# Gathers that start by the transposes of the same block, transposes two k-tiles ahead of products, and a block's end taken bank by bank

## The chip, the cores and the metric

One Trainium2 chip, one of its cores. The metric is the device time of one execution in microseconds (us), median over several runs. The engines are TensorE (PE in the profile, its weight loads PEld), VectorE (DVE), ScalarE (ACT), GpSimd (POOL) and SyncE (SP), each with its own instruction stream; they meet only in semaphores.

## What is computed

A recommendation model on 2048 samples. 26 categorical features each pick a row from a table of 12500 rows (a weight of the first order and a vector of 64), 13 continuous features scale a weight and a vector of their own. From these come a sum of first order, a factorisation term and a network of two hidden layers with batch normalisation over all samples:

```python
E = jnp.concatenate([emb_cat, emb_cont], axis=1)          # 2048 x 39 x 64
s = jnp.sum(E, axis=1)
fm_second = 0.5 * jnp.sum(s * s - jnp.sum(E * E, axis=1), axis=1)
h = jax.nn.relu(_batchnorm(deep @ W1 + b1, g1, be1))      # 2496 -> 1024
h = jax.nn.relu(_batchnorm(h @ W2 + b2, g2, be2))         # 1024 -> 512
deep_out = (h @ W3 + b3)[:, 0]
out_pos = jax.nn.sigmoid(bias + fm_first + fm_second + deep_out)[:, None]
```

Layer 1 can't be normalised before all 2048 samples have been through it, so layer 2 starts after the last product of layer 1.

## The kernel before

The samples are taken in 8 blocks of 256 (two tiles of 128 samples). In a block the 26 categorical features are 13 **slots** of two features each: `k` counts the slots, which are also the k-tiles of layer 1 (two vectors of 64 make 128 rows of the contraction). `emb` has room for each of the 13 slots once. What follows is called slot (b, k).

- **GpSimd** (L232 to L246) issues four indirect DMAs for each slot (two tiles, two features; L243), each of which gathers 128 rows of 260 bytes from the table in HBM. Ahead of a slot it waits until the slot's place in `emb` is free: its transposes (`transposed`, L235), its indices (`idx_ready`), its sum (`summed`) and its squares (`squared`), all of the block before. So it can run 13 slots, one whole block, ahead of TensorE.
- **TensorE** transposes a slot as soon as it has landed (`transpose`, L684 on, two transposes at L690, the second of which counts up `transposed`), and multiplies the transposed slot by its rows of W1 (`multiply`, eight products of 128x128 by 128x256 at L699, each of them two instructions in the trace). The results stay in four banks of PSUM over all 13 slots of a block. Transposes stand one slot ahead of the products: `transpose(b, k)`, `multiply(b, k - 1)`. A block begins with `continuous` (L726: the continuous features and the bias, which also clears the banks) and ends with the last slot's products, `misc_products` of the next block (L716, L717) and the next block's first transposes.
- **ScalarE** squares a slot when it has landed (L277) and copies the transposed slot from PSUM to `x_sb` (`x_copy`, L270), which it can do when `transposed` has counted that slot, and which `multiply` waits for. There are three places in PSUM for transposed slots (`TP`). At the end of a block it copies the four banks to `h1` (`sums_out`, L283), which frees them for the next block's `continuous`.
- **VectorE** sums a slot up (L467), puts the same slot's indices of the next block in place (L448), and at the end of a block computes the factorisation terms and the statistics of the four banks (L501).

In the last block ScalarE and VectorE also split W2 in a high and a low part (L314, L528), one of its eight k-tiles per slot. Then come the normalisation of layer 1, layer 2 (L759, three products each) and the output. The order on every engine is written out by hand; the loop over the blocks is a loop on each engine, except for the last block.

The loop of TensorE before, whose order the change touches most:

```python
misc_products(0)
transpose(0, 0)
with pe.Fori(0, BLOCKS - 1) as b:
    continuous(b)
    for k in range(1, KT):
        transpose(b, k)
        multiply(b, k - 1)
    multiply(b, KT - 1)
    misc_products(b + 1)
    transpose(b + 1, 0)
```

## Time and profile before

| | |
|---|---|
| median of 3 runs | 803.73 us (803.24 to 805.97) |
| the profiled execution | 802.88 us, of which the span of the core's instructions is 801.1 us |
| busy in that span | TensorE 626.3 us, GpSimd 393.6 us, ScalarE 209.3 us, VectorE 146.2 us |
| gathers | 416 in 104 slots, the last issued 642 us after the span's start |
| TensorE's granted clock, mean | 0.853 of full speed |

The profile shows one execution. A timeline row gives start, duration, engine, line, operation, what it writes and reads, and in brackets how long the engine had been idle before and what ended that idle time. Busy shares are means over stages of quite different kind: up to 642 us gathers are running, from then on there are none.

### The profile page before, as it was taken

What the parts mean: (1) busy time and instruction counts of PE and PEld (TensorE: products, weight loads), DVE (VectorE), ACT (ScalarE), POOL (GpSimd) and SP (SyncE); (2) the same over time, 40 slices, a digit from 0 to 9 for tenths busy, and PEclk for the clock granted to TensorE, in tenths of its full rate; (3) what the DMA queues carried; (4) which work ended last, traced back from release to release, by engine and by line L of the source; (5) the groups of instructions that cost most, each with busy time, mean ns of one, the idle gap of its engine ahead of it and who ended that gap; (6) DMA issues with size and microseconds to landing.
All of it is one profiled execution on the core that took longest, in us unless ns stands there. A gap on an engine that the chain in (4) does not pass through costs nothing.

```text
span 801.1 us, 8491 instructions
## 1 busy us (share of the span) xinstructions
PE 626.3 (78%) x2533; PEld 502.2 (63%) x2533; DVE 146.2 (18%) x469; ACT 209.3 (26%) x682; POOL 393.6 (49%) x423
## 2 busy tenths in 40 slices
PE   7411677887779757978698779587976799899998
PEld 1310556666668546867586668465755688778887
DVE  2011000320022001300140004000500032175445
ACT  0100112311122212211222113111311133299756
POOL 6775557466646565666566655666566600000000
PEclk9555889989889888789779987888789899999999
DMA  9932233223313232233223322332433200000000
GB/s 274 297 27 22 20 22 24 18 23 23 23 18 24 20 23 20 21 23 23 21 20 23 22 22 18 22 22 24 121 21 23 23 5 1 0 1 1 1 0 2
DMA packets 18250, 26.78 MB, mean 33 GB/s; under 512 B 7827, under 2 KB 8059, under 8 KB 18236
## 3 DMA queue, kind: packets, MB, share of 16 engines
q0 software_dynamic: 13312, 13.87, 22.3%
q1 hardware_dynamic: 4608, 12.66, 4.5%
q8 instruction: 8, 0.13, 0.1%
q10 hardware_dynamic: 316, 0.07, 0.0%
q14 instruction: 6, 0.05, 0.0%
HBM read 26.56 MB, written 0.02 MB: 33 GB/s over the span
## 4 chain that ended last, share of the span: by engine, by line
PE 46%; another core or an unknown queue 33%; issue 12%; ACT 6%; DVE 1%; ACTq 1%; DVEq 0%
PE bank L699 29%; PE bank L759 9%; PE bank L726 4%; ACT junk L277 3%; PE bank L690 3%; ACT h L393 1%; ACT x_sb L270 1%; PE bank L716 0%; ACTq L277 0%; DVE h L634 0%; DVE stats L577 0%; PE bank L795 0%; PE bank L717 0%; ACTq L276 0%
## 5 line engine op out<-in xcount | busy, mean ns | idle before, releaser
L699 PE MATMUL bank<-x_sb,w_sb 128*128 128x256 f32 x1664 | 440.8, 425 | 133.7 <-ACT x_sb L270 90.8
L243 POOL DMA_INDIRECT emb<-in_table,idx_now x416 | 392.8, 944 | 247.8 <-issue 113.0
L699 PEld LDWEIGHTS bank<-x_sb,w_sb 128*128 128x128 f32 x1664 | 351.5, 217 | 198.8 <-ACT x_sb L270 100.8
L270 ACT ACTIVATE x_sb<-bank 128x256 f32<-128x256 f32 x104 | 39.4, 378 | 476.6 <-remote 289.8
L501 DVE BATCH_NORM_STATS2 stats<-h x56 | 20.3, 416 | 498.0 <-ACT h L283 289.1
L277 ACT ACTIVATE junk<-emb 128x128 bf16<-128x128 f32 x208 | 63.6, 306 | 12.2
L690 PE MATMUL bank<-ident,emb 128*128 128x128 f32 x208 | 44.1, 290 | 15.3 <-issue 15.3
L759 PE MATMUL bank<-hhi,w2hi 128*128 128x512 f32 x128 | 50.5, 395 | 0.4 <-issue 0.4
L759 PE MATMUL bank<-hhi,w2lo 128*128 128x512 f32 x128 | 50.7, 396 | 0.0
L726 PE MATMUL bank<-cont_sb,m_sb 14*128 14x256 f32 x128 | 45.9, 529 | 4.7 <-ACT h L283 4.7
L690 PEld LDWEIGHTS bank<-ident,emb 128*128 128x128 f32 x208 | 28.8, 146 | 31.6 <-issue 22.6
L467 DVE TENSOR_TENSOR bank<-emb,bank 128x260 f32<-128x260 f32 x91 | 41.3, 454 | 9.1 <-DMA emb<-in_table,idx_now 7.8
L726 PEld LDWEIGHTS bank<-cont_sb,m_sb 14*128 14x128 f32 x128 | 32.9, 264 | 14.3 <-ACT h L283 5.4
L277 ACT ACTIVATION_READ_ACCUMULATOR junk<-emb (+1 forms) x208 | 39.4, 189 | 0.0
L759 PE MATMUL bank<-hlo,w2hi 128*128 128x512 f32 x128 | 39.0, 396 | 0.0
L283 ACT ACTIVATE h<-bank 128x512 f32 (+1 forms) x32 | 18.2, 596 | 50.7 <-remote 26.9
L334 ACT ACTIVATE hhi<-h,bn 128x512 fp32r<-128x512 f32 x32 | 25.9, 808 | 9.8 <-PE bank L759 7.5
L759 PEld LDWEIGHTS bank<-hhi,w2hi 128*128 128x128 f32 x128 | 24.0, 187 | 6.6 <-issue 0.8
L759 PEld LDWEIGHTS bank<-hlo,w2hi 128*128 128x128 f32 x128 | 23.9, 187 | 6.2 <-DVE hlo L571 0.4
L759 PEld LDWEIGHTS bank<-hhi,w2lo 128*128 128x128 f32 x128 | 24.0, 187 | 5.9
L571 DVE TENSOR_TENSOR hlo<-hfull,hhi 128x512 fp32r<-128x512 f32 x32 | 22.1, 690 | 30.8 <-ACT hfull L342 30.8
L342 ACT ACTIVATE hfull<-h,bn 128x512 f32<-128x512 f32 x32 | 25.7, 803 | 0.0
(78 smaller groups left out, 178.8 us busy)
## 6 DMA issues: line engine op xcount, KB each, us to landing
emb<-in_table,idx_now POOLq DMA_INDIRECT x416
w_sb<-in_w SPq DMA_DIRECT2D x13, 512.0 KB
h<-in_w SPq DMA_DIRECT2D x6, 512.0 KB
w2raw<-in_w SPq DMA_DIRECT2D x8, 256.0 KB
h<-in_w SPq DMA_DIRECT2D x1, 256.0 KB
idx_all<-in_cat SPq DMA_DIRECT2D x1, 182.0 KB, 2.7
cont_sb<-in_cont_t SPq DMA_DIRECT2D x8, 13.0 KB
diag<-in_cont_diag ACTq DMA_DIRECT2D x1, 45.5 KB, 2.0
```

The source lines that it names most:

```text
L243: nc.gpsimd.indirect_dma_start(out=emb[:, j, at:at + ROW], out_offset=None, in_=table, in_offset=bass.IndirectOffsetOnAxis(ap=idx_now[:, j ...
L270: nc.scalar.activation(x_sb[:, k, :], tp[k % TP], ACT.Copy).then_inc(x_ready, 1)
L277: nc.scalar.activation(junk[:, :], emb[:, j, k * PAIR + 1:k * PAIR + 1 + P], ACT.Square, accum_out=esq[:, ds(b * BT + j, 1), k]).then_inc( ...
L334: nc.scalar.activation(hhi[:, k, :], src, ACT.Relu, bias=bn1[:, SHIFT, k:k + 1], scale=bn1[:, SCALE, k:k + 1]).then_inc(h_high, 1)
L342: nc.scalar.activation(hfull[:, i % 2, :], h1[:, k, n * NB2:(n + 1) * NB2], ACT.Relu, bias=bn1[:, SHIFT, k:k + 1], scale=bn1[:, SCALE, k:k ...
L467: nc.vector.tensor_tensor(tot, rows, tot, ALU.add).then_inc(summed, 1)
L501: nc.vector.bn_stats(stats1[:, c, ds(b, 1), :].rearrange("p b s -> p (b s)"), h1[:, c, ds(b * BC, BC)]).then_inc(stats1_done, 1)
L571: nc.vector.tensor_tensor(hlo[:, k, :], hfull[:, i % 2, :], hhi[:, k, :].bitcast(f32), ALU.subtract).then_inc(h_split, 1)
L690: done = nc.tensor.transpose(tp[s][:, j * P:(j + 1) * P], emb[:, j, k * PAIR + 1:k * PAIR + 1 + P], ident[:, :])
L699: return nc.tensor.matmul(acc[c], w1_sb[:, k, c * P:(c + 1) * P], x_sb[:, k, :], start=False, stop=stop, skip_group_check=True)
L726: done = nc.tensor.matmul(acc[c], m_sb[:, c * P:(c + 1) * P], cont_sb[:, :], start=(c % 2 == 0), stop=False, skip_group_check=True)
L759: done = nc.tensor.matmul(bank2(n, m), w[:, k, cols], x[:, k, :], start=(k == 0 and i == 0), stop=(k == C1 - 1 and i == 2))
```

## The change

Five things, on four engines:

- GpSimd's wait on `transposed` is no longer for the slot's own place in the block before but for the slot three earlier: slot (b, k) may be gathered when three slots before it has been transposed (`AHEAD = 3`; in the first block five, `AHEAD_FIRST = 5`). The other three waits are the same. The first block is written out ahead of the loop.
- TensorE's transposes stand two slots ahead of the products (`LEAD = 2`) in place of one.
- The end of a block is a new function, `finish`: the products of the last two slots are taken bank by bank, so that a bank is full after four products; the next block's `misc_products` and first transposes stand behind the second bank, its second transposes behind the fourth (`NEXT_AT`). ScalarE and VectorE do the next block's first two slots at the same places among their copies and statistics, and the squares of the continuous features move into the middle of the block.
- In the last block transposes stand two ahead up to slot 10 (`CAUGHT_UP`), then the products of slot k - 1 come before the transposes of slot k, as they did from slot 8 on before.
- Two spare products (`BETWEEN`) follow each of two groups of products near the very end. `idx_all` gets 52 more columns of zeros, since VectorE now places indices for a block after the last one, which nobody gathers by.

```diff
@@ -33,8 +33,12 @@
 TP = 3
 CONT_KT = -(-CONT // 2)
 NB2 = 512
-LAST_CAUGHT_UP = 8
+LEAD = 2
+CAUGHT_UP = 10
+AHEAD = 3
+AHEAD_FIRST = 5
 WARM_PRODUCTS = 7
+BETWEEN = 2
 ADDED_BY_PE = 2
 N2 = BATCH // NB2
@@ -193,7 +197,9 @@
             return bank[(n + 1) % 2 * C2 + m][:, :]
-        W2_AT = {k: k - 1 for k in range(1, C1 + 1)}
+        W2_AT = {k: k - LEAD for k in range(LEAD, C1 + LEAD)}
+
+        NEXT_AT = {1: 0, 3: 1}
         block = ctx.enter_context(nc.Block())
@@ -229,9 +235,11 @@
             pool.wait_ge(ident_zero, 1)
             nc.gpsimd.affine_select(out=ident[:, :], in_=ident[:, :], compare_op=ALU.is_equal, fill=0.0,
                                     base=0, pattern=[[-1, P]], channel_multiplier=1).then_inc(ident_made, 1)
-            with pool.Fori(0, BLOCKS) as b:
+
+            def gather(b, ahead):
+
                 for k in range(KT):
-                    pool.wait_ge(transposed, b * KT + (k + 1))
+                    pool.wait_ge(transposed, b * KT + (KT + k + 1 - ahead))
                     pool.wait_ge(idx_ready, b * KT + (k + 1))
                     pool.wait_ge(summed, b * KT + (k + 1))
                     pool.wait_ge(squared, b * (BT * KT) + BT * (k + 1))
@@ -244,6 +252,10 @@
                                 out=emb[:, j, at:at + ROW], out_offset=None, in_=table,
                                 in_offset=bass.IndirectOffsetOnAxis(ap=idx_now[:, j, f:f + 1], axis=0),
                             ).then_inc(gathered[k], 16)
+
+            gather(0, AHEAD_FIRST)
+            with pool.Fori(1, BLOCKS) as b:
+                gather(b, AHEAD)
         @block.scalar
         def _(act):
@@ -294,17 +306,24 @@
                 nc.scalar.activation(cont_sq[:, :], cont_sb[0:CONT, :], ACT.Square).then_inc(cont_sq_ready, 1)
             cont_squares(0)
+            for k in range(LEAD):
+                square(0, k)
+                x_copy(0, k)
             with act.Fori(0, BLOCKS - 1) as b:
-                for k in range(KT):
+                for k in range(LEAD, KT):
                     square(b, k)
                     x_copy(b, k)
-                cont_squares(b + 1)
+                    if k == KT // 2:
+                        cont_squares(b + 1)
                 for m in range(ACC_BANKS):
                     sums_out(b, m)
+                    if m in NEXT_AT:
+                        square(b + 1, NEXT_AT[m])
+                        x_copy(b + 1, NEXT_AT[m])
             b = BLOCKS - 1
-            for k in range(KT):
+            for k in range(LEAD, KT):
                 x_copy(b, k)
                 if k < ADDED_EARLY:
                     square(b, k)
@@ -501,22 +521,29 @@
                     nc.vector.bn_stats(stats1[:, c, ds(b, 1), :].rearrange("p b s -> p (b s)"),
                                        h1[:, c, ds(b * BC, BC)]).then_inc(stats1_done, 1)
+            def start_block(b, k):
+
+                add_up(b, k)
+                stage_indices(k, (b + 1) * BT)
+                if k == 0:
+                    keep_misc(b)
+
+            for k in range(LEAD):
+                start_block(0, k)
             with dve.Fori(0, BLOCKS - 1) as b:
-                for k in range(KT):
+                for k in range(LEAD, KT):
                     add_up(b, k)
                     stage_indices(k, (b + 1) * BT)
-                    if k == 0:
-                        keep_misc(b)
                 dve.wait_ge(summed, (b + 2) * KT)
                 fm_terms(b, tot)
                 for m in range(ACC_BANKS):
                     stats(b, m)
+                    if m in NEXT_AT:
+                        start_block(b + 1, NEXT_AT[m])
             b = BLOCKS - 1
-            for k in range(KT):
-                if k == 0:
-                    keep_misc(b)
+            for k in range(LEAD, KT):
                 if k < ADDED_EARLY:
                     add_up(b, k)
                 if k == ADDED_EARLY - 1:
@@ -706,6 +733,20 @@
                     if k == KT - 1 and c % 2:
                         done.then_inc(acc_full, 1)
+            def finish(b):
+
+                for k in range(KT - LEAD, KT):
+                    x_wait(b, k)
+                for m in range(ACC_BANKS):
+                    for k in range(KT - LEAD, KT):
+                        for c in (2 * m, 2 * m + 1):
+                            done = product(k, c, k == KT - 1)
+                    done.then_inc(acc_full, 1)
+                    if m in NEXT_AT:
+                        if NEXT_AT[m] == 0:
+                            misc_products(b + 1)
+                        transpose(b + 1, NEXT_AT[m])
+
             def misc_products(b):
                 pe.wait_ge(cont_in, 16 * (b + 1))
@@ -728,23 +769,24 @@
                 done.then_inc(cont_used, 1)
             misc_products(0)
-            transpose(0, 0)
+            for k in range(LEAD):
+                transpose(0, k)
             with pe.Fori(0, BLOCKS - 1) as b:
                 continuous(b)
-                for k in range(1, KT):
+                for k in range(LEAD, KT):
                     transpose(b, k)
-                    multiply(b, k - 1)
-                multiply(b, KT - 1)
-                misc_products(b + 1)
-                transpose(b + 1, 0)
+                    multiply(b, k - LEAD)
+                finish(b)
             b = BLOCKS - 1
             continuous(b)
-            for k in range(1, LAST_CAUGHT_UP):
+            for k in range(LEAD, CAUGHT_UP + 1):
                 transpose(b, k)
-                multiply(b, k - 1)
-            for k in range(LAST_CAUGHT_UP, KT):
+                multiply(b, k - LEAD)
+            for k in range(CAUGHT_UP + 1 - LEAD, CAUGHT_UP):
+                multiply(b, k)
+            for k in range(CAUGHT_UP + 1, KT):
                 multiply(b, k - 1)
                 transpose(b, k)
             multiply(b, KT - 1)
@@ -803,12 +845,16 @@
             for n in range(ADDED_BY_PE):
                 pe.wait_ge(u_ready, (C2 - 2) * N2 + n + 1)
                 z_parts(0, n, ones[:, :])
-            for _ in range(WARM_PRODUCTS):
-                nc.tensor.matmul(bank[C2 + 1][:, :], w2hi[:, 0, 0:P], hhi[:, 0, :], start=True, stop=True)
+            def keep_warm(times):
+                for _ in range(times):
+                    nc.tensor.matmul(bank[C2 + 1][:, :], w2hi[:, 0, 0:P], hhi[:, 0, :], start=True, stop=True)
+
+            keep_warm(WARM_PRODUCTS)
             m = C2 - 1
             for n in range(ADDED_BY_PE):
                 pe.wait_ge(out2_ready, m * N2 + n + 1)
                 z_parts(m, n, w3[:, m:m + 1], True)
+                keep_warm(BETWEEN)
             for n in range(ADDED_BY_PE, N2):
                 pe.wait_ge(u_ready, m * N2 + n + 1 - ADDED_BY_PE)
                 done = z_parts(0, n, ones[:, :], True)
```

On TensorE the order within a block is the same chain of transposes and products, shifted by one slot. Its end, from the last products of the loop body on, was this before (L716, L717: `misc_products`; L690: transposes; L732: the loop's branch; L726: `continuous`):

```order
L699 MATMUL bank<-x_sb,w_sb 128x256 x8
L711 REGISTER_ALU
L712 ISA
L716 MATMUL bank<-ctab,cont_sb 128x65
L717 MATMUL bank<-cnorm,cont_sq 128x1
L716 MATMUL bank<-ctab,cont_sb 128x65
L717 MATMUL bank<-cnorm,cont_sq 128x1
L687 REGISTER_ALU
L690 MATMUL bank<-ident,emb 128x128 x2
L732 REGISTER_ALU
L732 COMPARE_AND_BRANCH
L726 MATMUL bank<-cont_sb,m_sb 128x256 x8
```

and is this now (L726: products; L757, L758: `misc_products`; L717: transposes):

```order
L726 MATMUL bank<-x_sb,w_sb 128x256 x8
L752 REGISTER_ALU
L753 ISA
L757 MATMUL bank<-ctab,cont_sb 128x65
L758 MATMUL bank<-cnorm,cont_sq 128x1
L757 MATMUL bank<-ctab,cont_sb 128x65
L758 MATMUL bank<-cnorm,cont_sq 128x1
L714 REGISTER_ALU
L717 MATMUL bank<-ident,emb 128x128 x2
L726 MATMUL bank<-x_sb,w_sb 128x256 x8
L715 REGISTER_ALU
L717 MATMUL bank<-ident,emb 128x128 x2
```

The next block's transposes of slots 0 and 1 now stand before and behind the last eight products, where before slot 0's came after all of them and slot 1's after `continuous`.

On TensorE at the end of the last block, from the transposes of slot 9 to the last products of layer 1 (L717: transposes, L726: products):

```order
L717 MATMUL bank<-ident,emb 128x128 x2
L726 MATMUL bank<-x_sb,w_sb 128x256 x8
L717 MATMUL bank<-ident,emb 128x128 x2
L726 MATMUL bank<-x_sb,w_sb 128x256 x24
L717 MATMUL bank<-ident,emb 128x128 x2
L726 MATMUL bank<-x_sb,w_sb 128x256 x8
L717 MATMUL bank<-ident,emb 128x128 x2
L726 MATMUL bank<-x_sb,w_sb 128x256 x8
```

Behind slot 10's transposes stand the products of three slots (8, 9 and 10), and only then the transposes of slot 11; slot 12's transposes follow the products of slot 11.

## Rows read from the trace of the kernel before

**Rows 1.** The page, busy time of each engine.
```profile
PE 626.3 (78%) x2533; PEld 502.2 (63%) x2533; DVE 146.2 (18%) x469; ACT 209.3 (26%) x682; POOL 393.6 (49%) x423
```
**Rows 2.** Groups by line: busy us, mean ns of one, idle before, its releasers.
```profile
L699 PE MATMUL bank<-x_sb,w_sb 128*128 128x256 f32 x1664 | 440.8, 425 | 133.7 <-ACT x_sb L270 90.8 <-issue 42.8
L243 POOL DMA_INDIRECT emb<-in_table,idx_now x416 | 392.8, 944 | 247.8 <-issue 113.0 <-ACT junk L277 93.4 <-DVE idx_now L448 25.9
...
L716 PE MATMUL bank<-ctab,cont_sb 13*128 13x65 f32 x32 | 7.6, 315 | 11.0 <-ACT cont_sq L294 10.2 <-issue 0.8
...
L717 PE MATMUL bank<-cnorm,cont_sq 13*128 13x1 f32 x32 | 5.9, 248 | 1.6 <-issue 1.6
```
**Rows 3.** The waits, longest in total: us in all, times, longest one.
```profile
ACT x_sb L270 <- remote: 289.8, 28, 27.1
```
**Rows 4.** The timeline of TensorE, 108 to 121 us: start, us, what [idle before].
```profile
109.05 0.38 PE L690 MATMUL bank<-ident,emb 128*128 128x128 f32 x2
...
112.72 0.38 PE L690 MATMUL bank<-ident,emb 128*128 128x128 f32 x2
...
120.54 0.70 PE L699 MATMUL bank<-x_sb,w_sb 128*128 128x256 f32 x2 [3.76 <-ACT x_sb L270]
```
**Rows 5.** The timeline of ScalarE, 108 to 121 us, the copies to x_sb.
```profile
109.46 0.38 ACT L270 ACTIVATE x_sb<-bank 128x256 f32<-128x256 f32 x1 [5.06 <-PE bank L690]
...
120.10 0.38 ACT L270 ACTIVATE x_sb<-bank 128x256 f32<-128x256 f32 x1 [9.44 <-remote]
```
**Rows 6.** The timeline of GpSimd, 102 to 121 us, first and last of twelve gathers.
```profile
102.98 0.94 POOL L243 DMA_INDIRECT emb<-in_table,idx_now  x1 [3.29 <-ACT junk L277]
...
116.70 0.94 POOL L243 DMA_INDIRECT emb<-in_table,idx_now  x1 [0.31 <-issue]
120.95 0.94 POOL L243 DMA_INDIRECT emb<-in_table,idx_now  x1 [3.31 <-ACT junk L277]
```
**Rows 7.** The timeline of GpSimd, where three other runs of gathers begin or end.
```profile
4.88 1.14 POOL L243 DMA_INDIRECT emb<-in_table,idx_now  x1 [3.31 <-DVE idx_now L448]
...
73.73 0.94 POOL L243 DMA_INDIRECT emb<-in_table,idx_now  x1 [0.30 <-issue]
85.00 0.94 POOL L243 DMA_INDIRECT emb<-in_table,idx_now  x1 [10.33 <-ACT junk L277]
...
483.55 0.94 POOL L243 DMA_INDIRECT emb<-in_table,idx_now  x1 [5.33 <-DVE idx_now L448]
...
495.90 0.94 POOL L243 DMA_INDIRECT emb<-in_table,idx_now  x1 [2.67 <-PE bank L690]
```
**Rows 8.** The timeline of ScalarE, the copies to x_sb that follow these runs.
```profile
84.15 0.38 ACT L270 ACTIVATE x_sb<-bank 128x256 f32<-128x256 f32 x1 [27.06 <-remote]
...
495.05 0.38 ACT L270 ACTIVATE x_sb<-bank 128x256 f32<-128x256 f32 x1 [7.85 <-remote]
...
518.62 0.38 ACT L270 ACTIVATE x_sb<-bank 128x256 f32<-128x256 f32 x1 [9.44 <-remote]
```
**Rows 9.** The timelines of GpSimd and VectorE, 68 to 73 us: slot (0, 12).
```profile
68.74 0.94 POOL L243 DMA_INDIRECT emb<-in_table,idx_now  x1 [0.30 <-issue]
...
72.09 0.43 DVE L467 TENSOR_TENSOR bank<-emb,bank 128x260 f32<-128x260 f32 x1 [4.48 <-DMA emb<-in_table,idx_now]
```
**Rows 10.** Windows, L699 alone: us, PE busy (x), PEld busy (x), clock, DMA.
```profile
102.50:109.00 6.50, 6.44 (x16) 5.07 (x16) 0.54 0.31 18
109.00:113.00 4.00, 3.89 (x18) 3.13 (x18) 1.00 0.41 30
```
**Rows 11.** The timeline of TensorE at the start.
```profile
31.82 0.69 PE L690 MATMUL bank<-ident,emb 128*128 128x128 f32 x2
32.43 7.19 PE L726 MATMUL bank<-cont_sb,m_sb 14*128 14x256 f32 x16
```
**Rows 12.** The timelines of GpSimd and TensorE: last gather, last transposes of layer 1.
```profile
641.18 0.94 POOL L243 DMA_INDIRECT emb<-in_table,idx_now  x1 [0.30 <-issue]
...
695.91 0.38 PE L690 MATMUL bank<-ident,emb 128*128 128x128 f32 x2
```

More of the change, by code:

```diff
@@ L85, in build @@
     diag = place("diag", [P, CONT_KT * CONT], f32)
-    idx_all = place("idx_all", [P, TILES * CAT], i32)
+    idx_all = place("idx_all", [P, (TILES + BT) * CAT], i32)
     idx_off = place("idx_off", [P, CAT], i32)
@@ L203, in _ @@
             sp.dma_start(idx_all[:, 0:first], cat[:, 0:first]).then_inc(idx_first, 16)
-            sp.dma_start(idx_all[:, first:], cat[:, first:]).then_inc(idx_in, 16)
+            sp.dma_start(idx_all[:, first:TILES * CAT], cat[:, first:]).then_inc(idx_in, 16)
             rows = w1[CAT * DIM:, :]
@@ L419, in _ @@
             nc.vector.memset(eps[:, :], EPS).then_inc(eps_ready, 1)
+            nc.vector.memset(idx_all[:, TILES * CAT:], 0)
             nc.vector.memset(cont_sb[:, :], 1.0).then_inc(cont_ones, 1)
```

## The prediction

> **What bounds the kernel now.** I read the page's busy times first, then the costliest groups, the waits, and last the timelines of one stretch engine by engine. TensorE is busy for 626 of 801 us and GpSimd for 394 [rows 1], so neither is full. Layer 1's products have been idle for 134 us, 91 of them for ScalarE's copies, and the gathers have stood still for 248 us, of which 113 is the 0.3 us between two gathers [rows 2]. ScalarE, which TensorE waits for, has itself waited 290 us in 28 long waits, which the profile puts down to "remote" [rows 3]. So three engines wait for each other, and the question is who starts the circle.
>
> One stretch shows it. TensorE finishes slot 7's transposes at 113.10 us [rows 4]. The copy of slot 7 needs nothing but the count of these transposes, and it starts at 120.10; the copy of slot 6 had started 0.03 us after its transposes (109.43, 109.46) [rows 4, 5]. So a count that TensorE sent reached ScalarE 7.0 us late, and TensorE, which has no further copied slot to multiply, stands still for 3.76 us. Meanwhile GpSimd had issued twelve gathers without a pause, from 102.98 to 117.64; it stops because its next slot waits for the same late count, and starts 0.85 us after the copy does [rows 5, 6]. (The row names ScalarE's squares as what ended that stop, but the square in question was long done.)
>
> When does the late count come? Four runs of unbroken gathers, from the first one's start to the copy that was held up [rows 5 to 8]: 8 gathers (from 483.55) 11.50 us; 12 (from 102.98) 17.12; 16 (from 495.90) 22.72; 56 (from 4.88, last one at 73.73) 79.27. That is a line: 0.2 us plus **1.41 us a gather**, though gathers are issued every 1.25 us. Some transposes early in a run get through at once, as slot 6's 6.5 us after the run's start; later ones mostly wait until GpSimd has stopped and 1.41 us have gone by for each of its gathers. What the count queues behind, the trace doesn't tell; I take the line as a measured rule. So the cycle of today is three slots: 17.12 us until the counts come and 0.85 until GpSimd starts again, 17.97 us (102.98 to 120.95) [rows 6], or 5.99 us a slot. From slot 14 at 85.00 to the end of slot 103 at 642.12 [rows 7, 12] it is 557.1 us for 90 slots, 6.19 each; the ends of blocks add 0.2 x 13 = 2.6 us a block.
>
> The second thing to see is the lag. GpSimd runs a block ahead, so when its last gather is issued at 641.18, TensorE still has a block to do: slot 12 of the last block is transposed at 695.91 [rows 12], 54 us after its gather. Layer 2 can't start before. From that transpose to the span's end are 801.1 - 695.9 = 105.2 us.
>
> **The change, part by part.**
> *GpSimd three slots ahead.* This takes nothing from a gather; it takes the lag away. The last gather can't be issued before slot 100 is transposed, so TensorE has a few slots left after it, not thirteen. What it may cost is GpSimd's lead: a new stop whenever the count of three slots earlier is late, and it will be late by the same rule. With a run's start at 0, its slots a, a+1 and a+2 end at 4.7, 9.7 and 14.7 us and land some 2.4 us later (a gather issued by 69.68 is used at 72.09 [rows 9]). Slot a+3 needs the count of slot a, which landed at 7 and so is too late to get through at once. GpSimd stops at 14.7, the counts come at 17.1, and by then a+1 and a+2 have landed and been transposed too. So the next run has three slots again: **18.0 us for three slots**, as now. A run of two would be 0.2 + 8 x 1.41 + 0.85 = 12.3 us, 6.2 a slot; of one 6.7 a slot; with no stop and 1.41 us a gather as the only limit 5.66. These are the bounds; I take three, since the runs of the trace are mostly of that length.
>
> *Transposes two ahead of products.* In such a cycle TensorE must hand over three counts while it can multiply only what was copied before. With a lead of one it would stand at products of a slot whose count is withheld; with two, the transposes of a+1 and a+2 wait only for landings. Its own work is three groups of 3.46 us (16/18 of 3.89 [rows 10]) and transposes of 0.38 each [rows 4], 11.5 of 18 us. The work itself is neither more nor less: zero, covered by these 6 us.
>
> *A block's end bank by bank.* Banks fill one after the other while products still run, so copies, the next block's transposes and `continuous` overlap. The most it can give is the 2.6 us a block of above, the least is a loss of the same size, since a next slot's transposes now need the last slot's count. I take a loss of 1 us for each of seven ends, because one run in three starts where a count is missing and is cut to two slots.
>
> *The start.* Slots 0 to 4 are issued by 29.7 us, at the 1.25 us a gather at which the first run goes. The first transposes are done at 32.5 [rows 11]; their count comes when 20 gathers are through, 4.88 + 0.2 + 28.2 = 33.3, against 84 us for the second slot's now. GpSimd starts again at 34.2. `continuous` takes 7.19 us [rows 11] before slot 2's transposes, so this run has two slots (to 46.5); two of three follow, to 82.5, when slot 13 starts. Slot 14 then starts at 87.5, against 85.00 now: 2.5 us lost.
>
> *The last block.* Slot 11's transposes stand behind slot 10's products, and slot 12's behind slot 11's. Slot 11's count is withheld until the last run is through, so after that come its copy and one group of products before slot 12's transposes: 0.4 + 3.5 us, taken as 4. If slot 10's count is withheld too, it is 8.
>
> *Spare products, 52 columns of zeros, squares moved.* The four spare products stand in TensorE's waits for ScalarE near the very end, half a us either way, which I leave out; the others lie beside the gathers: zero.
>
> **The sum.** 91 slots from 82.5: thirty cycles of 17.97 and a last slot of 4.7 make 626.3; seven ends of 1 us, 633.3; the last counts come 2.4 us later, 635.7; slot 12's transposes 4 us after that, 639.7; and 105.2 us to the end: a span of 744.9, in place of 801.1. What lies around the span is 1.8 us: 746.7. The median of the runs is 0.9 us above the profiled execution: **747.6 us**. The gain is almost all lag: the gathers end 9 us earlier than now, the rest comes from the 54 us.
>
> **Rivals.**
> *Quick counts, faster (0.13).* Shorter runs might let the counts through, as those that come in a run's first 6.5 us. Then GpSimd seldom stops and the limit is 5.66 us a slot: 91 x 5.66 = 515 in place of 544, so 29 us less, 719. For it speaks that some counts are let through in the middle of a run today; against it, that slot a lands only at 7 us.
>
> *Short runs (0.17).* If only two counts are ready when a run ends, the runs have two slots: 91 x 6.2 = 564, 20 us more, and with 2.6 us at each block's end (11 more) 779. This is what happens if TensorE's products of one slot stand before the next transposes for too long.
>
> *TensorE at its low clock, slower (0.07).* At the low level, 1.2 GHz for most of the window (mean 0.54), a group takes 6.44 us against 3.46 at the full 2.4 GHz [rows 10]; the mean now is 440.8 / 104 = 4.24 [rows 2], so about a quarter of the groups are slow. It falls after TensorE stood still, as before 120.54 or the slow group of 102.5. In the new order TensorE waits for a landing ahead of every slot, so there will be more and shorter pauses. If s is the share of slow groups, a block costs 13 x (3.46 + 2.98 s + 0.5) plus 9 us: 7.19 for `continuous` at that clock [rows 11] and (7.6 + 5.9) / 8 for `misc_products` [rows 2]. TensorE becomes the bound when that passes 78 us (s = 0.45), and the kernel is slower than before when a block takes (695.9 - 82.5) / 7 = 87.6, at s = 0.7. At s = 0.75 the time is 817 us. Against it: three groups in 18 us leave TensorE about as idle as it is now, and the clock came back within one group each time.
> [...] Taken to its end (s = 1) a block would be 100 us and the kernel some 885 us. [...]
>
> *The change doesn't do what it says (0.01).* The wait is on a constant three slots back, so the lag can't stay; only a lead that was never used would leave the time as it is.
>
> **How the numbers follow.** The forecast has 0.62, the rivals have 0.13, 0.17, 0.07 and 0.01. The range takes in quick counts and short runs with a few us on both sides: 712 to 784. A measurement of this kernel tells about 0.3%, 2.4 us, from no change. All cases but the slow clock (0.07) and the change without effect are faster; some of the short runs, with one slot each, would end near the time of before. So faster 0.90, same 0.02, slower 0.08.
>
> **What would show it.** Right: the last gather is issued between 625 and 645 us and slot (7, 12) transposed within 10 us of it; "remote" waits of the copies go on, with cycles near 18 us for three slots; the part from there to the end still takes 105 us. Wrong: gathers in long unbroken runs and an end of gathers below 610 (quick counts); runs of four or eight gathers (short runs); a granted clock below 0.7 while gathers run and products waiting for nothing (slow clock).

## The result, and the profile after

The changed kernel takes **748.28 us** (median of 10 runs, 745.1 to 752.63) against 804.9 us before (10 runs beside it): a ratio of 0.9292, 95% interval 0.9263 to 0.9322. The forecast was 747.6 us. The profiled execution of the changed kernel has a span of 750.4 us and took 752.15 us; before it was 801.1 and 802.88 us.

Where the 50.7 us of span went can be read at two instants, the start of the last gather and of slot (7, 12)'s transposes. Before, these were 641.18 and 695.91 us [rows 12]. On GpSimd and on TensorE of the changed kernel (timeline rows as ahead of the prediction):

```profile
634.33 0.95 POOL L251 DMA_INDIRECT emb<-in_table,idx_now  x1 [0.30 <-issue]
```
```profile
613.49 0.44 PE L717 MATMUL bank<-ident,emb 128*128 128x128 f32 x2 [0.71 <-DMA emb<-in_table,idx_now]
613.76 3.19 PE L726 MATMUL bank<-x_sb,w_sb 128*128 128x256 f32 x14
618.82 0.38 PE L726 MATMUL bank<-x_sb,w_sb 128*128 128x256 f32 x1 [1.87 <-issue]
621.62 0.58 PE L726 MATMUL bank<-x_sb,w_sb 128*128 128x256 f32 x1 [2.43 <-issue]
623.03 0.37 PE L717 MATMUL bank<-ident,emb 128*128 128x128 f32 x1 [0.82 <-issue]
624.42 0.37 PE L717 MATMUL bank<-ident,emb 128*128 128x128 f32 x1 [1.02 <-issue]
624.59 5.54 PE L726 MATMUL bank<-x_sb,w_sb 128*128 128x256 f32 x16
629.97 0.38 PE L717 MATMUL bank<-ident,emb 128*128 128x128 f32 x2
630.19 10.53 PE L726 MATMUL bank<-x_sb,w_sb 128*128 128x256 f32 x48
640.55 0.38 PE L717 MATMUL bank<-ident,emb 128*128 128x128 f32 x2
641.41 3.72 PE L726 MATMUL bank<-x_sb,w_sb 128*128 128x256 f32 x16 [0.47 <-ACT x_sb L282]
644.96 0.38 PE L717 MATMUL bank<-ident,emb 128*128 128x128 f32 x2
```

The gathers end 6.9 us earlier (641.18 to 634.33). The lag from the last gather to the last transposes falls from 54.7 to 10.6 us, which gives 44.1. The rest of the kernel takes 750.4 - 644.96 = 105.4 us, 0.2 more than before. 6.9 + 44.1 - 0.2 is within rounding of the 50.7. So 44 of the 50.7 us are lag, and the gathers end only 1% earlier.

The costliest groups of the changed kernel (busy us, mean ns of one, idle before and what ended it) beside [rows 2]:

```profile
L726 PE MATMUL bank<-x_sb,w_sb 128*128 128x256 f32 x1664 | 438.5, 418 | 55.2 <-issue 47.1 <-ACT x_sb L282 6.7
L251 POOL DMA_INDIRECT emb<-in_table,idx_now x416 | 393.4, 946 | 240.3 <-issue 129.0 <-ACT junk L289 81.7 <-remote 10.9
```

The products wait 55 us in place of 134, and hardly for ScalarE's copies any more: 6.7 us in place of 90.8. GpSimd stands still for as long as before (240 and 248 us), as the circle of waits is still there. ScalarE's copies still wait for counts that TensorE has long sent (waits, longest in total: us in all, times, longest one), 194 us against 290 [rows 3]:

```profile
DVE bank L487 <- DMA emb<-in_table,idx_now: 337.4, 67, 8.5
ACT x_sb L282 <- remote: 193.9, 28, 11.6
```

The first row is new at the top: VectorE's sums, which waited for landings for 7.8 us in all before, now follow the landings themselves. That is the lag that is gone, seen from another engine.

The windows of the changed kernel, in which the gathers end at 635 and the last transposes stand at 645 (us, busy time of PE, PEld, DVE, ACT and POOL, granted clock of TensorE, DMA share, GB/s):

```profile
0.00:635.00 635.00, 509.81 (x2031) 397.59 (x2032) 90.39 (x338) 131.24 (x547) 393.90 (x423) 0.87 0.34 42
635.00:645.00 10.00, 9.53 (x46) 8.10 (x45) 0.00 (x0) 0.38 (x1) 0.27 (x1) 1.00 0.08 5
645.00:750.00 105.00, 102.24 (x464) 82.62 (x462) 57.97 (x134) 78.90 (x134) 0.00 (x0) 0.99 0.00 1
```

While gathers run, the granted clock is 0.87; in the same view of the kernel before it is 0.82 up to 642 us.

The start. GpSimd, TensorE and ScalarE of the changed kernel:

```profile
28.73 0.94 POOL L251 DMA_INDIRECT emb<-in_table,idx_now  x1 [0.30 <-issue]
34.15 0.94 POOL L251 DMA_INDIRECT emb<-in_table,idx_now  x1 [4.47 <-remote]
```
```profile
25.87 1.12 PE L717 MATMUL bank<-ident,emb 128*128 128x128 f32 x4
26.91 7.19 PE L767 MATMUL bank<-cont_sb,m_sb 14*128 14x256 f32 x16
```
```profile
33.34 0.38 ACT L282 ACTIVATE x_sb<-bank 128x256 f32<-128x256 f32 x1 [8.56 <-remote]
```

The first two slots are transposed by 26.99 us, 5.5 us earlier than the forecast had it, and still the copy starts at 33.34, where the line of 0.2 + 1.41 us for each of 20 gathers puts it (4.72 + 0.2 + 28.2 = 33.1). It was the gathers that set this time, not the transposes.

A run in the middle, GpSimd, ScalarE and TensorE: 16 gathers from 438.61, the last at 457.33.

```profile
438.61 0.94 POOL L251 DMA_INDIRECT emb<-in_table,idx_now  x1 [3.49 <-ACT junk L289]
...
457.33 0.94 POOL L251 DMA_INDIRECT emb<-in_table,idx_now  x1 [0.30 <-issue]
462.30 0.94 POOL L251 DMA_INDIRECT emb<-in_table,idx_now  x1 [4.03 <-ACT junk L289]
```
```profile
446.71 0.36 ACT L282 ACTIVATE x_sb<-bank 128x256 f32<-128x256 f32 x1
461.45 0.38 ACT L282 ACTIVATE x_sb<-bank 128x256 f32<-128x256 f32 x1 [9.64 <-remote]
```
```profile
445.73 0.44 PE L717 MATMUL bank<-ident,emb 128*128 128x128 f32 x2 [0.95 <-DMA emb<-in_table,idx_now]
...
450.74 0.44 PE L717 MATMUL bank<-ident,emb 128*128 128x128 f32 x2 [1.11 <-DMA emb<-in_table,idx_now]
...
459.90 3.32 PE L726 MATMUL bank<-x_sb,w_sb 128*128 128x256 f32 x6 [3.12 <-issue]
```

The transposes that end at 446.17 are copied 0.54 us later. Those that end at 451.18 are copied at 461.45, 10.3 us later and 22.84 us after the run's start; the line says 0.2 + 16 x 1.41 = 22.76, and ten of the kernel's twelve runs of 16 gathers have their copy 22.75 to 22.96 us after their start. GpSimd starts again 0.85 us after that copy. Over the whole kernel 68 of the 104 copies start more than 1 us after their transposes end (55 of 104 before); below, these are called **late counts**, though in 29 of the 68 (20 of the 55) ScalarE was at work right up to the copy, so that the count itself may have been there before.

What idle time the products have left is almost all "issue" (47.1 of 55.2 us): TensorE stops there, as ahead of 459.90, waiting for nothing that the profile shows.

### The profile page after: what moved, and what is told of

It reads as the page before. It is cut to its first block, busy times and chain, and to the rows that moved or that the text cites. A ratio compares the mean times of both kernels' runs of the same rounds, so it can differ in the third digit from the quotient of the medians.

```text
span 750.4 us, 8558 instructions
## 1 busy us (share of the span) xinstructions
PE 621.6 (83%) x2537; PEld 488.3 (65%) x2537; DVE 148.4 (20%) x472; ACT 210.5 (28%) x682; POOL 394.2 (53%) x423
## 3 DMA queue, kind: packets, MB, share of 16 engines
q0 software_dynamic: 13312, 13.87, 23.8%
## 4 chain that ended last, share of the span: by engine, by line
PE 49%; issue 21%; another core or an unknown queue 9%; POOL 9%; DMA 7%; ACT 3%; ACTq 1%; POOLq 0%; DVE 0%; SPq 0%; DVEq 0%
PE bank L726 27%; PE bank L801 12%; POOL emb L251 9%; DMA emb<-in_table,idx_now 6%; PE bank L717 3%; PE bank L767 2%; ACT junk L289 2%; PE bank L700 2%; PE bank L757 1%; PE bank L837 1%; DMA h<-in_w 1%; ACT x_sb L282 1%; PE bank L758 0%; PE bank L850 0%
## 5 line engine op out<-in xcount | busy, mean ns | idle before, releaser
L726 PE MATMUL bank<-x_sb,w_sb 128*128 128x256 f32 x1664 | 438.5, 418 | 55.2 <-issue 47.1
L726 PEld LDWEIGHTS bank<-x_sb,w_sb 128*128 128x128 f32 x1664 | 344.7, 212 | 121.5 <-issue 63.7
L487 DVE TENSOR_TENSOR bank<-emb,bank 128x260 f32<-128x260 f32 x91 | 39.5, 435 | 354.2 <-DMA emb<-in_table,idx_now 337.4
L717 PE MATMUL bank<-ident,emb 128*128 128x128 f32 x208 | 47.6, 303 | 61.2 <-issue 31.6
L717 PEld LDWEIGHTS bank<-ident,emb 128*128 128x128 f32 x208 | 27.2, 148 | 88.0 <-DMA emb<-in_table,idx_now 41.2
L801 PE MATMUL bank<-hhi,w2lo 128*128 128x512 f32 x128 | 50.7, 396 | 0.0
L767 PE MATMUL bank<-cont_sb,m_sb 14*128 14x256 f32 x128 | 38.0, 457 | 0.0
L767 PEld LDWEIGHTS bank<-cont_sb,m_sb 14*128 14x128 f32 x128 | 28.0, 224 | 6.9 <-issue 1.5
```

What stands on the lines that cost most here:

```text
L487: nc.vector.tensor_tensor(tot, rows, tot, ALU.add).then_inc(summed, 1)
L717: done = nc.tensor.transpose(tp[s][:, j * P:(j + 1) * P], emb[:, j, k * PAIR + 1:k * PAIR + 1 + P], ident[:, :])
L726: return nc.tensor.matmul(acc[c], w1_sb[:, k, c * P:(c + 1) * P], x_sb[:, k, :], start=False, stop=stop, skip_group_check=True)
L767: done = nc.tensor.matmul(acc[c], m_sb[:, c * P:(c + 1) * P], cont_sb[:, :], start=(c % 2 == 0), stop=False, skip_group_check=True)
L801: done = nc.tensor.matmul(bank2(n, m), w[:, k, cols], x[:, k, :], start=(k == 0 and i == 0), stop=(k == C1 - 1 and i == 2))
```

## The experiments

Each ratio is against the kernel before in runs on the same chip. "Lag" is, here, from the end of the last gather to the end of slot (7, 12)'s transposes, in the profiled execution (54.2 us before, 10.1 us after the change).

**The wait alone, and the rest alone.** The first kernel is the one before with GpSimd's new wait and nothing else; the second is the changed one with that wait opened again to 13 slots.

```diff
-                    pool.wait_ge(transposed, b * KT + (k + 1))
+                    pool.wait_ge(transposed, b * KT + (KT + k + 1 - ahead))
```

> The kernel before with GpSimd's wait alone (three slots ahead, five in the first block); transposes stay one slot ahead, the block's end as before. Lag theory: nearly all of the gain is GpSimd's lost lead, so 745 to 775 us, with slot (7, 12) transposed within 15 us of the last gather. Rival (the lead of two is what lets three counts be ready when a run of gathers ends): runs of one or two slots, 780 us or more.

```diff
-AHEAD = 3
-AHEAD_FIRST = 5
+AHEAD = 13
+AHEAD_FIRST = 13
```

> The changed kernel with GpSimd's wait put back to 13 slots (the whole block), all else as changed. Lag theory: TensorE stays about a block behind, the last gather near 630 us and slot (7, 12) transposed 40 to 55 us later: 785 to 805 us. Rival (the orders on TensorE and ScalarE are what gains): 760 us or less.

The wait alone: 752.7 us (745.86 to 756.24), ratio 0.9409 (0.9339 to 0.9478), lag 7.7 us in the profiled execution, the fastest of the four. The rest alone: 783.36 us, a little under the 785 to 805 that the lag theory gave, 0.9777 (0.9687 to 0.9866), and its lag is still 53.6 us, though its gathers end at 620.6 us. So the wait carries most of the gain. What the order of transposes, products and block ends adds to it is about 1% by the medians, with intervals that all but touch; with the lag in place it gives 2%.

**Does GpSimd's rate make the counts late?** A short memset on GpSimd behind every gather, which the next slot waits for, gives gathers that come slower and a stop of about 1 us behind each slot; nothing else is added. In the changed kernel (128 bytes a partition) and in the one before (256 bytes):

```diff
+            def pool_pace(i):
+                nc.gpsimd.memset(pace[:, i, :], 0).then_inc(paced, 1)
...
+                    pool.wait_ge(paced, b * (4 * KT) + (4 * k + 4))
                     pool.sem_inc(slot_open, 1)
...
                             ).then_inc(gathered[k], 16)
+                            pool_pace(2 * j + half)
```

> The changed kernel with one small memset on GpSimd behind each gather, which stretches the 1.25 us between gathers' starts to some 1.35 to 1.5 us. Queue theory (each gather holds something for 1.41 us that TensorE's counts wait behind): where the spacing reaches 1.41 us the counts come at once, GpSimd hardly stops, the gathers end near 416 times the spacing (590 to 615 us) and the kernel takes 705 to 735 us; where it stays below, runs get longer but counts are still late. Rival (counts are withheld by gathers as such, whatever their spacing): each gather costs 0.1 to 0.25 us more, 40 to 100 us in all: 790 us or more.

> The kernel before with such a memset (twice as long) behind each gather, GpSimd's wait as before. Queue theory: counts come at once, TensorE, which needs 4 us for a slot, follows GpSimd's 5.8 us a slot closely without being told to, and the block's lag is gone: 715 to 745 us. Rival (the lag comes from GpSimd's permission to run 13 slots ahead): the lag stays, 800 us or more.

Changed kernel with 128 bytes: about 6.0 us a slot, 4 late counts in place of 68, lag 5.1 us, 745.58 us (745.1 to 745.98), 0.9305 (0.9248 to 0.9363). A GpSimd that does more work costs nothing here. Kernel before with 256 bytes: 6.4 us a slot, no late count, 786.13 us, 0.9812 (0.9751 to 0.9872), though its gathers end 33 us later than without. Its last gather and last transposes:

```profile
674.08 0.95 POOL L249 DMA_INDIRECT emb<-in_table,idx_now  x1 [0.17 <-issue]
```
```profile
677.54 0.44 PE L697 MATMUL bank<-ident,emb 128*128 128x128 f32 x2 [0.42 <-DMA emb<-in_table,idx_now]
```

GpSimd may still run 13 slots ahead there, but the lag is 3 us. So the permission alone makes no lag. Both kernels have the counts on time, as the queue theory had it, but neither its times (705 to 735 and 715 to 745 us) nor the rivals' (790 and 800 or more) came: the memsets stretched a slot more than was assumed.

**How long must the stop be?** Now one memset behind a slot's last gather, of 64, 384, 224 and 144 bytes, and 64 bytes behind every second slot. All in the changed kernel.

```diff
+            def pool_pace(k, i):
+                if i == 3 and k in PACED:
+                    nc.gpsimd.memset(pace[:, k % 2, :], 0).then_inc(paced, 1)
...
+                    if (k - 1) % KT in PACED:
+                        pool.wait_ge(paced, b * len(PACED) + sum(i < k for i in PACED) + 1)
                     pool.sem_inc(slot_open, 1)
...
+                            pool_pace(k, 2 * j + half)
```

> The changed kernel with one short memset (64 bytes a partition) on GpSimd behind the last gather of each slot, which the next slot waits for. Three gathers at 1.25 us, one of 0.94 and a stop of about 1.0 us make a slot of about 5.7 us, a little under the 4 x 1.41 + 0.2 = 5.84 us that the gathers of a slot take to get through. Theory (TensorE's counts are held back until all gathers issued so far are through): the stop ends about 0.1 us too soon, so over 30 of the 104 counts are still late by more than 1 us and the time stays at 735 to 755 us. Rival (any stop of GpSimd lets the counts through, whatever its length): under 10 late counts, a steady 5.7 us a slot, gathers end at about 598 us, time 707 to 718 us.

> As the run with 64 bytes, but the memset of 384 bytes makes the stop longer: about 5.95 us a slot, just over the 5.84 us. Theory and rival both: under 10 late counts, steady slots, the last gather issued at about 4.8 + 104 x 5.95 = 624 us, time 732 to 742 us. Told apart by the comparison with the 64-byte run: by the theory this one, with the slower GpSimd, is the same or faster; by the rival it is 20 us or more slower.

> The 64-byte memset only behind every second slot (seven of a block's thirteen): about 5.4 us a slot on average, eight gathers between two stops of about 1 us. Theory: at a stop some 1.6 us of gathers are still to get through (0.2 + 8 x 1.41 = 11.5 us against 9.7 us of issuing), so the stop is too short, over 50 counts are late, runs go on until the permission three slots back stops them, time 735 to 755 us. Rival: counts come at every stop, under 15 late ones, last gather at about 570 us, time 680 to 695 us.

> The stop behind each slot's gathers between the two sizes already run: memset of 224 bytes, stop about 1.10 us, 5.79 us a slot against 5.65 (64 bytes, 54 late counts) and 5.93 (384 bytes, 6 late counts). Theory (counts come once all gathers issued are through, 0.2 + 1.41 us each, 5.84 us for a slot): late counts between those two, 15 to 35, the last gather at 608 to 620 us, time 720 to 731 us, as fast as the 64-byte run or faster. Rival (the stop's length changes nothing but the pace): about 54 late counts, time 739 us, 0.14 us a slot times 61 above 730.

> As before with 144 bytes: stop about 1.04 us, 5.73 us a slot. Theory: 30 to 50 late counts, time 722 to 732 us, between the 64-byte and the 224-byte run in late counts.

| memset | undisturbed period of a slot, us | late counts | last gather ends, us | median, us | ratio |
|---|---|---|---|---|---|
| none (the change) | 5.0 | 68 | 635.3 | 748.28 | 0.9292 (0.9263 to 0.9322) |
| 64, every second slot | 5.4 | 62 | 625.9 | 740.77 | 0.9216 (0.9165 to 0.9268) |
| 64 | 5.66 | 54 | 620.2 | 730.3 | 0.9072 (0.9035 to 0.911) |
| 144 | 5.74 | 53 | 625.5 | 740.5 | 0.9169 (0.912 to 0.9217) |
| 224 | 5.81 | 49 | 624.2 | 737.24 | 0.911 (0.9067 to 0.9154) |
| 384 | 5.94 | 6 | 630.1 | 741.33 | 0.9216 (0.9182 to 0.9249) |

The count of late ones drops between 5.81 and 5.94 us a slot, and the line puts four gathers at 0.2 + 4 x 1.41 = 5.84. In the six that are left at 384 bytes ScalarE was at work right up to the copy; the copies ahead of which it stood still are 36 to 40 in each of the other kernels of the table, and none here. The theory was right on that edge, and the rival that any stop lets the counts through fell.

But the theory's times were wrong. The 64-byte kernel was to stay at 735 to 755 us and took 730.3: its counts are late nearly as often as the change's, but by less (267 us summed over all 104 slots, against 382), and its stops for them are fewer (12 against 32) and take 2.3 to 3.4 us where most of the change's take 2.6 to 4.5. The two sizes in between were to be graded (30 to 50 late counts and 722 to 732 us at 144 bytes, 15 to 35 and 720 to 731 at 224); they have nearly as many as 64 bytes and are slower than that, and the 737.24 us of the 224-byte kernel are what the rival of that run gave (739: the stop changes nothing but the pace). And the 384-byte kernel, within the 732 to 742 us given for it, was to be as fast as the 64-byte one or faster (by the rival, 20 us slower or more) and is 11 us slower.

With the 384-byte stop the copies' waits on "remote" are gone from the head of the list, and landings stand there (its waits):

```profile
DVE bank L497 <- DMA emb<-in_table,idx_now: 417.6, 82, 8.2
ACT junk L299 <- DMA emb<-in_table,idx_now: 343.8, 75, 7.5
POOL emb L260 <- issue: 163.8, 356, 1.2
PEld bank L727 <- DMA emb<-in_table,idx_now: 140.2, 63, 3.9
```

The 64-byte kernel is the fastest by its ratio: 0.9072 against the change's 0.9292, with intervals that don't touch. The 224-byte one (0.911) can't be told from it; the runs of 144 and 224 bytes were on another chip than the others with a stop, so ratios are to be compared and not times.

**Two slots ahead in place of three.**

```diff
-AHEAD = 3
+AHEAD = 2
```

> The changed kernel with GpSimd two slots ahead in place of three (AHEAD = 2). Theory (0.2 us + 1.41 us a gather until the counts come, 0.85 us until GpSimd starts again): runs of two slots, 12.3 us each, 6.15 us a slot, so 91 slots take 560 us, the last gather is issued at about 645 us and the time is 755 to 768 us, 1 to 2% slower than the change. Rival (shorter runs let more counts through at once): under 40 late counts, 5.7 to 5.9 us a slot, time 720 to 740 us.

752.03 us, 0.9349 (0.9315 to 0.9384). Neither the runs of two slots nor the quick counts came: runs of twelve gathers are still the most frequent, at the 18.0 us that the line gives (217.6 to 235.6), and 45 counts are late. The line holds, but how long a run gets does not follow from the permission, as one count or two still get through early in a run.

**The stop without the wait.** The kernel before with the 224-byte stop, to see whether the stop alone takes the lag away at that pace.

```diff
+            def pool_pace(k, i):
+                if i == 3 and k in PACED:
+                    nc.gpsimd.memset(pace[:, k % 2, :], 0).then_inc(paced, 1)
...
                     pool.wait_ge(transposed, b * KT + (k + 1))
...
+                            pool_pace(k, 2 * j + half)
```

> The kernel before, with the 224-byte stop behind each slot and nothing else of the change: GpSimd may still run 13 slots ahead, transposes stand one slot ahead. Theory (the lag of 54 us at the end comes from counts held back while gathers run unbroken, and a GpSimd that is as slow as the counts lets no lag build up): slot (7, 12) transposed within 10 us of the last gather, last gather at 605 to 625 us, time 720 to 740 us: the whole gain of the change without its wait. Rival (the permission to run a block ahead makes the lag): the lag grows over the blocks to 40 us or more, time 760 us or more.

764.72 us, 0.9462 (0.9415 to 0.9509), lag 37.8 us at the end and up to 67 in the middle, 70 late counts: the rival came, and the theory that the rate alone decides fell. Copies and transposes of one stretch (ScalarE, then TensorE):

```profile
325.68 0.38 ACT L280 ACTIVATE x_sb<-bank 128x256 f32<-128x256 f32 x1 [2.48 <-issue]
330.95 0.38 ACT L280 ACTIVATE x_sb<-bank 128x256 f32<-128x256 f32 x1 [4.07 <-remote]
336.75 0.38 ACT L280 ACTIVATE x_sb<-bank 128x256 f32<-128x256 f32 x1 [4.59 <-PE bank L700]
342.62 0.38 ACT L280 ACTIVATE x_sb<-bank 128x256 f32<-128x256 f32 x1 [4.68 <-PE bank L700]
348.44 0.38 ACT L280 ACTIVATE x_sb<-bank 128x256 f32<-128x256 f32 x1 [4.62 <-remote]
```
```profile
328.94 0.38 PE L700 MATMUL bank<-ident,emb 128*128 128x128 f32 x2
332.61 0.38 PE L700 MATMUL bank<-ident,emb 128*128 128x128 f32 x2
336.29 0.38 PE L700 MATMUL bank<-ident,emb 128*128 128x128 f32 x2
340.74 0.38 PE L700 MATMUL bank<-ident,emb 128*128 128x128 f32 x2
```

TensorE goes ahead at 3.7 us a slot, until its products have to wait for a copy; the copies start 5.3 to 5.9 us apart, about one to each slot that GpSimd issues (5.81 us). While that goes on the lag hardly shrinks: it is 56.2 us at slot (3, 8), whose transposes end at 341.12, and 57.8 at slot (3, 12). This stretch is an example and not the rule: 19 of the kernel's 103 distances between copies are 5.7 to 6.0 us, 47 are shorter and 37 longer, and from slot (1, 1) on the lag goes up and down between 36 and 67 us. The lag needs both: counts that are late, and a permission that lets GpSimd go on meanwhile. It is 54 us with both (the kernel before), 7.7 with late counts alone (the wait alone), 3 with the permission alone (256 bytes) and 5.7 with neither (the change with 384 bytes). The change took the permission away; the 384-byte stop takes the late counts away.

**By gather or by row?** The changed kernel with half the rows in each gather. The other half of the embeddings stays zero, so it computes something else, and its gathers begin behind that zeroing.

```diff
-                                out=emb[:, j, at:at + ROW], out_offset=None, in_=table,
-                                in_offset=bass.IndirectOffsetOnAxis(ap=idx_now[:, j, f:f + 1], axis=0),
+                                out=emb[0:P // 2, j, at:at + ROW], out_offset=None, in_=table,
+                                in_offset=bass.IndirectOffsetOnAxis(ap=idx_now[0:P // 2, j, f:f + 1], axis=0),
```

> The changed kernel with 64 rows in each gather in place of 128; the other half of the embeddings stays zero, so the result is that of other data, and the gathers start some 4 us later, behind the zeroing. Theory A (what holds the counts back takes time by rows): the 1.41 us a gather fall to about 0.7; if a gather is still issued every 1.25 us, under 10 of the 104 counts are late by more than 1 us, the stops of GpSimd vanish and the last gather is issued at about 5.0 x 104 = 530 to 560 us. Theory B (it takes time by gather, whatever its rows): counts are late as in the change, 50 or more of 104, in runs of 8 to 16 gathers, if gathers are issued faster than every 1.41 us.

One run, 756.31 us, 65 late counts. A run of 16 gathers on GpSimd, the copy that follows it, and the gathers' queue on the page (packets, MB, share of 16 DMA engines):

```profile
365.15 0.91 POOL L252 DMA_INDIRECT emb<-in_table,idx_now  x1 [2.96 <-ACT junk L290]
...
383.31 0.90 POOL L252 DMA_INDIRECT emb<-in_table,idx_now  x1 [0.30 <-issue]
388.87 0.91 POOL L252 DMA_INDIRECT emb<-in_table,idx_now  x1 [4.66 <-ACT junk L290]
```
```profile
388.02 0.38 ACT L283 ACTIVATE x_sb<-bank 128x256 f32<-128x256 f32 x1 [10.39 <-remote]
```
```profile
q0 software_dynamic: 13312, 6.95, 7.7%
```

388.02 - 365.15 = 22.87 us, where 128 rows had 22.84; eight of its ten runs of 16 gathers lie between 22.75 and 22.97. The same queue of the changed kernel has 13312 packets too, with 13.87 MB and 23.8%. So half the rows, half the bytes and a third of the DMA engines' time leave the 1.41 us a gather as they were: theory B. It isn't the amount of data that the counts wait for. Nor do the transfers pile up: in the change's run from 438.61 the last packet of a gather ends 1.9 to 2.3 us after the end of its issue, for the sixteenth as for the first (2.09 both), where a delay that grows by 0.16 us a gather (1.41 less 1.25) would have added 2.4 us. What did stay is 13312 / 416 = 32 packets to a gather; by their sizes in the trace 16 of them carry the rows (2080 bytes each, 1040 with half the rows) and 16 carry 4 bytes. The Trainium skill, "DMA: Bandwidth & Descriptors", section "Why a DMA increments its semaphore by 16 and not by 1", says that all 16 engines add one to the semaphore of a DMA issued by GpSimd, whatever its shape, which would be such a cost by gather; that TensorE's counts wait behind these additions no run here shows. The 16 packets of 4 bytes agree with the rule; the last of them has ended 1.1 us before the copy at 461.45, and with half the rows 2.6 us before the one at 388.02.

## Why the prediction came out, and where its steps missed

- **The circle and its line held.** 0.2 us and 1.41 us a gather gave the start (33.34 against 33.3), runs of 16 (22.84 against 22.76) and the restart of 0.85 us; GpSimd took up slot 5 at 34.15 against 34.2.
- **That the wait takes the lag away held**, and was shown by itself: 0.9409 with the wait alone. "Most of the gain is lag" came as 44 of 50.7 us.
- **Three-slot cycles missed.** Runs have 4 to 20 gathers, many of them 16, since a count that gets through early opens one slot more. The pace came out all the same, 91 slots in 550.05 us (85.22 to 635.27) against 550.8: by the line a run of 16 is 5.9 us a slot and one of 8 is 6.2, so a mixture costs what three slots do. That sum was right by an average, not by its step. The runs by the line make 542 us of the 550; the other 8 are about the 7 that the forecast had put down for block ends, but no run shows that they lie there.
- **The first runs missed.** The forecast had a run of two slots at 34.2; it had four, because `AHEAD_FIRST = 5` holds for the whole first block, so slots 5 to 8 ask for the counts of 0 to 3. A stop of 6.2 us ahead of the second block (79.0 to 85.2), where the permission falls from five slots to three, took more than that gave. Slot 13 came at 85.22 in place of 82.5, and the gathers ended 2.0 us later than forecast (635.3 and 633.3).
- **The last block was mis-sized, the term that missed most.** From the gathers' end to slot (7, 12)'s transposes the sum had 2.4 + 4 us; it was 9.7 (635.27 to 644.96), and the transposes ended just outside the 10 us from the last gather that the forecast had named as a sign of being right (10.6 from its start, 10.1 from its end). The forecast let slot 11's count be withheld and counted one group behind it. What TensorE's rows from 613 to 645 us show is the order itself: three groups (10.53 us) stand between slot 10's transposes and slot 11's. The order of the instructions ahead of the prediction showed them; the sum used one. And slot 10's transposes came only at 629.97: from 617 to 624.8 TensorE got through the last two of a group's 16 instructions and slot 9's transposes, with stops for "issue". It ran on with products when slot 8's copy started, at 624.55, which is when the line lets the counts of a run of 20 gathers through (from 595.9: 595.9 + 0.2 + 28.2 = 624.3). With the counts on time (384 bytes) the lag is 5.7 us against 10.1, so about 4 us of it belong to late counts. The wait alone, with the order of before, has groups and transposes in turn there and a lag of 7.7.
- **The tail** was 105.4 against 105.2 us. In all: 2.0 + 3.3 + 0.2 are the 5.5 us by which the span (750.4) passed the forecast (744.9); the median lay 4 us under the profiled execution this time, where the forecast had put it 0.9 above. That the forecast of the median came within 0.7 us is in part luck.
- **Rivals.** Quick counts did not come: late ones went from 55 to 68. Short runs came in part and were paid back by long ones. TensorE's slow clock did not come; the granted clock rose from 0.853 to 0.887, and while gathers run from 0.82 to 0.87. The forecast's reason for this rival was misread in part: the clock does not fall behind every stop. The group behind the stop of 3.76 us at 120.54 ran at full clock, and the one behind a stop of 5.00 us at 102.56 had 0.54 [rows 10]. In the kernel before, a timeline row and the window of L699 that belongs to 120.54:

```profile
102.56 6.65 PE L699 MATMUL bank<-x_sb,w_sb 128*128 128x256 f32 x16 [5.00 <-ACT x_sb L270]
120.50:124.20 3.70, 3.66 (x16) 2.96 (x16) 1.00 0.22 17
```

The Trainium skill ("TensorE: Matmul & The Clock Gate", section "Loop structure matters more than you think") names a long wait for a DMA between matmuls as what lets the clock fall. No run here shows that case: the transposes' waits for landings are near 1 us (0.95 ahead of 445.73, 1.11 ahead of 450.74), and in the 384-byte kernel, where there are 70 of them of at most 3.5 us, the clock was 0.925.

What stays open: what a count of TensorE queues behind, why some get through early in a run, and why in stretches of the 224-byte kernel without the wait one count comes to each slot of gathers. The runs show when, by gather and not by row, and nothing of where.

## What to carry to other kernels

Where an engine that runs ahead outpaces the signals of the one it feeds, look at the lag at the end, not only at busy shares: a permission that is never needed can cost its whole length there. Two ways to take it out were measured, a nearer permission and a slower producer; with both (a stop of about 1 us behind each slot on an engine that is half idle) the time went 2.4% further down (0.9072 / 0.9292). And a wait that the profile calls "remote" while its sender has long finished is worth a line fitted through three or four runs of different length: that line carried the forecast where the names of the releasers were misleading.

## What was not expected of the hardware

- A count from TensorE can come late, and keep ScalarE idle for up to 11.6 us (27.1 before), while GpSimd's gathers run unbroken, in time that goes by the number of gathers (1.41 us each at 128 rows and at 64), although each gather is issued in 0.94 or 0.91 us and every 1.25 or 1.21 us.
- A memset that nobody needs, on an engine that is half idle, made the kernel faster (0.9072 against 0.9292 of the time before): GpSimd then stops for 0.97 us behind each slot, and less often (12 times in place of 32) for the 2.6 to 4.5 us that a late count costs.
- TensorE itself stands still late in such runs ("issue", 47.1 us of its products' idle time), and goes on when the counts come. In the 384-byte kernel, where they are on time, its products wait 0.9 us in all, none of it "issue". No run here shows whether it is held by its own counts.
- Late counts fall in a step, from 49 at 5.81 us a slot to 6 at 5.94, and not along a slope.
